# A new order of the attention stages on every engine, with separate orders for fill, steady steps and drain

### What is the reference?

```python
def _L0_attn_ref(x, wq, wk, wv, wo, bo, cw1, ...):      # H = 16 heads of 8, WIN = 7
    Q, K, V = (heads(wq), heads(wk), heads(wv))
    Kp = jnp.pad(K, ((0, 0), (0, 0), (PAD, PAD), (0, 0)))
    Vp = jnp.pad(V, ((0, 0), (0, 0), (PAD, PAD), (0, 0)))
    idx = jnp.arange(l)[:, None] + jnp.arange(WIN)[None, :]
    scores = jnp.einsum('bhld,bhlwd->bhlw', Q, Kp[:, :, idx]) / np.float32(np.sqrt(DH))
    attn = jax.nn.softmax(scores, axis=-1)
    ...
    conn = jax.nn.softmax(cwt, axis=-1)[None, :, None, :]
    fw = attn * conn
    fw = fw / (fw.sum(axis=-1, keepdims=True) + 1e-09)
    out = jnp.einsum('bhlw,bhlwd->bhld', fw, Vp[:, :, idx])
    return out.transpose(0, 2, 1, 3).reshape(b, l, d) @ wo.T + bo

def _L0_ffn_ref(hidden_states, gate_w, gate_b, w1, w3, w2):      # top 2 of 8 experts
    probs = jax.nn.softmax(x @ gate_w + gate_b, axis=-1)
    top_w, top_idx = jax.lax.top_k(probs, TOP_K)
    ...
    h = jax.nn.silu(jnp.einsum('td,edf->tef', x, w1)) * jnp.einsum('td,edf->tef', x, w3)
    out_e = jnp.einsum('tef,efd->ted', h, w2)
    return jnp.einsum('ted,te->td', out_e, combine)

x = x + _L0_attn_ref(_layernorm(x), ...)     # x is (4, 1024, 128)
x = x + _L0_ffn_ref(_layernorm(x), ...)
```

### What does the change do?

The one order that each engine ran for all steps is replaced by three: one for the steps before 0 (FILL), one for steps 0 to 5 (STEADY), one for the rest (DRAIN). In the steady order of VectorE the score products `qk` stand first; before, they stood behind `pvs 0`, `residual`, `ln2` (the first pair) and behind `softmax_a` and `pvs 1` (the second). TensorE's order, ScalarE's and GpSimd's are permuted too, and some stages move to another step (VectorE's `ln1` and GpSimd's `add_bias` earlier, `weights`, `weight_2`, `w_hi_out`, `split_w` and GpSimd's `ln2` later). The stages themselves and their waits are the same.

```diff
--- before.py
+++ after.py
@@ -288,7 +288,9 @@
 
 
 
-        STEPS = range(-6, NC + 2)
+        FILL = range(-9, 0)
+        STEADY = range(6)
+        DRAIN = range(6, NC + 4)
 
         def tile_steps(first, last, stages):
 
@@ -436,19 +438,45 @@
                 nc.gpsimd.tensor_tensor(w_lo[:, m, c, :], w_raw[:, n % 4, :], w_hi[:, m, c, :].bitcast(F32),
                                         ALU.subtract).then_inc(w_split, 1)
 
-            for i in STEPS:
+            for i in FILL:
+                on(weight_2, i - 3)
+                on(split_w, i - 1, 1)
                 on(qk, i + 2, 4)
-                on(add, i, 0)
-                on(ln2, i - 1)
-                on(weigh, i + 1)
+                on(split_w, i - 1, 0)
+                on(ln2, i - 2)
                 on(add, i, 1)
                 on(qk, i + 2, 5)
                 on(qk, i + 2, 6)
-                on(weight_2, i - 2)
+                on(weigh, i + 1)
+                on(add_bias, i + 4)
+                on(add, i, 0)
                 on(ln1, i + 6)
-                on(add_bias, i + 1)
-                on(split_w, i + 1, 0)
-                on(split_w, i + 1, 1)
+            for i in STEADY:
+                on(qk, i + 2, 4)
+                on(ln2, i - 2)
+                on(split_w, i - 1, 0)
+                on(qk, i + 2, 5)
+                on(qk, i + 2, 6)
+                on(add, i, 0)
+                on(weigh, i + 1)
+                on(weight_2, i - 3)
+                on(add_bias, i + 4)
+                on(add, i, 1)
+                on(ln1, i + 6)
+                on(split_w, i - 1, 1)
+            for i in DRAIN:
+                on(ln2, i - 2)
+                on(add, i, 0)
+                on(qk, i + 2, 6)
+                on(qk, i + 2, 4)
+                on(ln1, i + 6)
+                on(qk, i + 2, 5)
+                on(split_w, i - 1, 0)
+                on(weight_2, i - 3)
+                on(weigh, i + 1)
+                on(add, i, 1)
+                on(add_bias, i + 4)
+                on(split_w, i - 1, 1)
 
 
             pool.wait_ge(places_ready, 1)
@@ -583,26 +611,45 @@
                     act.wait_ge(w_loaded[n % 4], 16 * (n // 4 + 1))
                     nc.scalar.copy(w_hi[:, n % 2, n // 2, :], w_raw[:, n % 4, :]).then_inc(w_hi_ready, 1)
 
-            for i in STEPS:
-                on(scoresT_out, i + 1)
-                if i == -1:
-                    exp(0)
+            for i in FILL:
+                on(x2nT_out, i - 2)
+                on(ln1, i + 5)
+                on(exp, i + 1)
+                on(w_hi_out, i)
+                if i == -4:
+                    connect_2()
+                on(gap_out, i - 2)
+                if i == -3:
+                    connect_3()
                 on(qkv_out, i + 4)
-                on(x2nT_out, i - 2)
-                if i >= 0:
-                    on(exp, i + 1)
-                on(ln2, i - 1)
-                on(w_hi_out, i + 1)
-                on(gap_out, i - 2)
                 on(fwT_out, i + 1)
                 on(xnT_out, i + 5)
-                on(ln1, i + 6)
-                if i == -6:
+                on(scoresT_out, i + 2)
+                if i == -9:
                     connect_1()
-                if i == -5:
-                    connect_2()
-                if i == -4:
-                    connect_3()
+                on(ln2, i - 1)
+            for i in STEADY:
+                on(exp, i + 1)
+                on(qkv_out, i + 4)
+                on(ln1, i + 5)
+                on(x2nT_out, i - 2)
+                on(fwT_out, i + 1)
+                on(xnT_out, i + 5)
+                on(scoresT_out, i + 2)
+                on(gap_out, i - 2)
+                on(w_hi_out, i)
+                on(ln2, i - 1)
+            for i in DRAIN:
+                on(scoresT_out, i + 2)
+                on(xnT_out, i + 5)
+                on(exp, i + 1)
+                on(ln1, i + 5)
+                on(x2nT_out, i - 2)
+                on(w_hi_out, i)
+                on(qkv_out, i + 4)
+                on(gap_out, i - 2)
+                on(ln2, i - 1)
+                on(fwT_out, i + 1)
 
 
             act.wait_ge(places_ready, 1)
@@ -808,35 +855,65 @@
                     dve.wait_ge(x2n_ready, c - 1)
                 measure(xs, stats2, moments2[:, c % 2], ln2_stats, c)
 
-            for i in STEPS:
-                on(pvs, i, 0)
+            for i in FILL:
+                on(qk, i + 2, 0)
+                on(gate, i - 2)
                 on(residual, i - 1)
                 on(ln2, i - 1)
-                if i >= 0:
-                    on(qk, i + 2, 0)
+                if i == -6:
+                    connect_1()
+                on(qk, i + 2, 1)
                 on(softmax_a, i + 1)
-                if i < 0:
-                    on(qk, i + 2, 0)
+                on(weights, i - 3)
+                if i == -1:
+                    consts()
+                on(ln1, i + 7)
                 on(pvs, i, 1)
+                if i == -4:
+                    connect_4()
+                on(choices, i - 2)
+                on(pvs, i, 3)
+                if i == -6:
+                    connect_2()
+                if i == -4:
+                    connect_5()
+                if i == -5:
+                    connect_3()
+                on(softmax_b, i + 1)
+                if i == -2:
+                    connect_6()
+                on(pvs, i, 2)
+                on(pvs, i, 0)
+            for i in STEADY:
+                on(qk, i + 2, 0)
                 on(qk, i + 2, 1)
-                on(ln1, i + 6)
+                on(residual, i - 1)
+                on(pvs, i, 0)
+                on(softmax_a, i + 1)
+                on(weights, i - 3)
+                on(pvs, i, 1)
+                on(ln2, i - 1)
                 on(softmax_b, i + 1)
                 on(pvs, i, 2)
+                on(ln1, i + 7)
                 on(gate, i - 2)
                 on(pvs, i, 3)
                 on(choices, i - 2)
-                on(weights, i - 2)
-                if i == -6:
-                    connect_1()
-                if i == -5:
-                    connect_2()
-                if i == -4:
-                    connect_3()
-                    connect_4()
-                if i == -3:
-                    connect_5()
-                    connect_6()
-                    consts()
+            for i in DRAIN:
+                on(weights, i - 3)
+                on(residual, i - 1)
+                on(pvs, i, 0)
+                on(softmax_a, i + 1)
+                on(pvs, i, 1)
+                on(qk, i + 2, 0)
+                on(ln2, i - 1)
+                on(pvs, i, 2)
+                on(qk, i + 2, 1)
+                on(gate, i - 2)
+                on(softmax_b, i + 1)
+                on(pvs, i, 3)
+                on(ln1, i + 7)
+                on(choices, i - 2)
 
 
             dve.wait_ge(counted, 1)
@@ -1042,17 +1119,49 @@
                                             skip_group_check=True)
                 last.then_inc(wo_done, 1)
 
-            for i in STEPS:
+            for i in FILL:
+                on(turn_scores, i + 1)
+                on(spread_pair, i, 2)
+                if i == -2:
+                    turn_conn()
+                if i == -3:
+                    connect()
+                on(out_unit, i, 0)
+                on(project, i + 4)
+                on(spread_pair, i, 1)
+                on(score, i + 2, range(FIRSTS))
+                on(out_unit, i, 2)
+                on(choose, i - 2)
+                on(turn2, i - 2)
                 on(spread_pair, i, 0)
-                if i >= 0:
-                    on(project, i + 4)
+                on(turn_fw, i + 1)
+                on(out_unit, i, 3)
+                on(out_unit, i, 1)
+                on(spread_pair, i, 3)
+                on(turn, i + 5)
+                on(out_unit, i, 4)
+                on(score, i + 2, range(FIRSTS, WIN))
+            for i in STEADY:
+                on(spread_pair, i, 0)
                 on(turn_scores, i + 1)
-                if i < 0:
-                    on(project, i + 4)
-                if i == -4:
-                    connect()
-                if i == -3:
-                    turn_conn()
+                on(score, i + 2, range(FIRSTS))
+                on(spread_pair, i, 1)
+                on(project, i + 4)
+                on(out_unit, i, 0)
+                on(turn2, i - 2)
+                on(spread_pair, i, 2)
+                on(score, i + 2, range(FIRSTS, WIN))
+                on(choose, i - 2)
+                on(out_unit, i, 1)
+                on(spread_pair, i, 3)
+                on(turn_fw, i + 1)
+                on(out_unit, i, 2)
+                on(turn, i + 5)
+                on(out_unit, i, 3)
+                on(out_unit, i, 4)
+            for i in DRAIN:
+                on(spread_pair, i, 0)
+                on(turn_scores, i + 1)
                 on(spread_pair, i, 1)
                 on(turn2, i - 2)
```

(7 more changed lines are left out.)

### What did one profiled run look like?

One profiled execution on the slowest core, in us unless ns is written; L12 is line 12 of the kernel. 1 busy time (PEld: TensorE's weight loads), 2 busy tenths in 40 slices (PEclk: granted clock), 3 DMA queues, 4 the chain that ended last, 5 costly groups with the idle time before them and its releaser, 6 DMA issues.

```text
span 490.6 us, 7822 instructions
## 1 busy us (share of the span) xinstructions
PE 394.5 (80%) x2210; PEld 289.7 (59%) x2210; DVE 262.0 (53%) x770; ACT 207.6 (42%) x440; POOL 283.3 (58%) x321
## 2 busy tenths in 40 slices
PE   6567897897959597872339999999999999999900
PEld 2222453553725264652227888888888888788800
DVE  4465737658282837454974454545445444444335
ACT  3655243524131313123843555555555555555500
POOL 3439849667463735520863766666676766667410
PEclk9898778997595878695557999999999999999965
DMA  5472010020201001001001111111111111111169
GB/s 165 121 210 91 8 43 1 0 66 1 64 1 39 27 25 41 23 22 44 1 7 28 50 45 50 48 46 51 44 48 48 48 50 44 45 44 50 33 205 319
DMA packets 26966, 28.15 MB, mean 57 GB/s; under 512 B 3680, under 2 KB 21472, under 8 KB 26928
## 3 DMA queue, kind: packets, MB, share of 16 engines
q1 hardware_dynamic: 21536, 17.48, 12.2%
q0 software_dynamic: 4544, 9.39, 7.1%
q10 hardware_dynamic: 848, 0.80, 0.6%
HBM read 18.71 MB, written 8.95 MB: 56 GB/s over the span
## 4 chain that ended last, share of the span: by engine, by line
PE 66%; DVE 18%; DMA 5%; issue 5%; POOL 3%; ACT 2%; SPq 1%; ACTq 0%; DVEq 0%; POOLq 0%
PE ps_att L1130 12%; PE ps_att L1040 9%; PE ps_pair L1025 7%; PE ps_fw L1121 6%; PE ps_score L979 4%; DVE attn_mem L726 4%; PE ps_proj L1112 3%; PE ps_pair L1112 3%; PE ps_proj L1114 3%; PE ps_pair L1113 3%; PE ps_proj L1113 3%; PE ps_pair L1114 3%; DVE attn_mem L873 2%; DVE values L795 2%; PE ps_fw L1013 2%
## 5 line engine op out<-in xcount | busy, mean ns | idle before, releaser
L480 POOL DMA_INDIRECT parts<-values,slot_meta x71 | 70.2, 988 | 51.2 <-ACT values L639 50.3
L473 POOL DMA_INDIRECT xn_mem<-token_rows,slot_meta x71 | 69.5, 978 | 27.3 <-issue 21.0
L924 DVE TENSOR_TENSOR soft_b<-soft_a,ps_pair 128x512 f32<-128x512 f32 x71 | 48.8, 688 | 54.1 <-ACT soft_a L626 48.4
L1130 PE MATMUL ps_att<-w_sb,hidT 128*128 x568 | 75.2, 275 | 0.6 <-ACT values L639 0.5
L795 DVE TENSOR_TENSOR values<-ps_pair,attn_mem 128x1024 f32<-128x1024 f32 (+1 forms) x32 | 34.8, 1088 | 69.7 <-PE ps_pair L1025 65.6
L1130 PEld LDWEIGHTS ps_att<-w_sb,hidT 128*128 128x128 f32 x568 | 69.0, 192 | 0.9 <-issue 0.9
L626 ACT ACTIVATE soft_a<-ps_proj 128x512 f32<-128x512 f32 x71 | 42.5, 598 | 45.0 <-PE ps_proj L1114 45.0
L632 ACT COPY hidT<-ps_fw 128x512 f32<-128x512 f32 x71 | 41.6, 586 | 38.4 <-PE ps_fw L1121 38.2
L1040 PEld LDWEIGHTS ps_att<-wo_sb,values 128*128 128x128 f32 x320 | 48.8, 239 | 13.7 <-issue 7.1
L1040 PE MATMUL ps_att<-wo_sb,values 128*128 128x128 f32 x320 | 53.1, 331 | 0.0
L1025 PE MATMUL ps_pair<-fwT,spread 32*128 32x512 f32 x112 | 44.0, 752 | 5.3 <-DVE values L795 5.3
(11 more groups left out here) (142 smaller groups left out, 676.4 us busy)
## 6 DMA issues: line engine op xcount, KB each, us to landing
w_raw_mem<-in_w SPq DMA_DIRECT2D x16, 256.0 KB, 3.6
attn_mem<-parts SPq DMA_DIRECT2D x8, 512.0 KB, 7.4
token_rows<-x2n SPq DMA_DIRECT2D x8, 260.0 KB, 3.6
x_tok<-in_x SPq DMA_DIRECT2D x8, 256.0 KB, 3.5
out_y<-x_tok SPq DMA_DIRECT2D x8, 256.0 KB, 5.3
xn_mem<-token_rows,slot_meta POOLq DMA_INDIRECT x71, 2.6
parts<-values,slot_meta POOLq DMA_INDIRECT x71, 2.3
w_raw_mem<-in_conn ACTq DMA_DIRECT2D x1, 504.9 KB, 4.1
```

The costliest lines, as they stand in the source:

```text
L473: nc.gpsimd.indirect_dma_start(out=xg[r], out_offset=None, in_=token_rows[:, :], in_offset=bass.IndirectOffsetOnAxis(ap=slot_meta[:, s, 0: ...
L480: nc.gpsimd.indirect_dma_start(out=parts[:, :], out_offset=bass.IndirectOffsetOnAxis(ap=slot_meta[:, s, 2:3].bitcast(U32), axis=0), in_=y[ ...
L924: nc.vector.tensor_tensor(hid[:, r % 2, :], sil[:, r % 2, :], ps_up[r % 2], ALU.mult).then_inc(hid_ready, 1)
L1130: last = nc.tensor.matmul(ps_y[:, 0:D], hidT[:, r % 2, j * P:(j + 1) * P], w2_sb[:, bass.ds(e, 1), j, :].rearrange("p a d -> p (a d)"), st ...
```

### How fast was the old version?

| | |
|---|---|
| median of 3 | 493.73 us (492.6 to 496.71) |
| the profiled execution | 492.6 us, span 490.6 us |
| busy: TensorE, weight load | 394.5 us (80%), 289.7 us (59%) |
| busy: GpSimd, VectorE, ScalarE | 283.3 us (58%), 262.0 us (53%), 207.6 us (42%) |
| attention loop | from the start to about 228 us |
| expert stage | from about 257 us |

### Faster or slower?

Run time went down by 11.4%.

| | before | after |
|---|---|---|
| median | 494.94 us (492.60 to 496.71) | 442.28 us (436.32 to 444.86) |
| ratio | | 0.8856, 95% interval 0.8759 to 0.8954 |
| profiled execution, span | 492.6 us, 490.6 us | 436.3 us, 434.4 us |

The time lies under the predicted range of 457 to 491 us.

A forecast was written before the change was run, and what follows sets the result against it. TensorE and its clock were taken as the bound. Six steps at 19 us instead of 22.5 to 23 save 21 to 24 us, fill and drain plus or minus 5 us: 472 us predicted, range 457 to 491.

The forecast's parts named there:

- The gap in front of the score matmuls closes once VectorE makes the products first: Each step, TensorE's 2.6 us idle before the first score matmuls closes with both products (1.20 and 1.85 us) at VectorE's head.
- The value products, now behind the score products, would not become the new wait: Before the second spread: value products wait behind 3.05 us of score products; TensorE idling there was only the way to slower.
- The danger named for the other side: TensorE idles before the second spread, the clock falls in every step, all take 26.8 us, kernel about 515 us; slower 0.13.
- A step becomes TensorE's own work, 17 us, plus small gaps, 18 to 20 us: Six steps from 47 to 185 us: each 18 to 20 us, with VectorE (13.4 us) and GpSimd (14 to 16) under that.
- the 19 of the sum: Step time used for the forecast: six steps at 19 us instead of 22.5 to 23 save 21 to 24 us.
- The new fill and drain are worth plus or minus 5 us: Before and after the steady steps: the new orders move the same work, allowed plus or minus 5 us.
- The expert stage is not touched: From 257 us on: the change leaves the expert stage as it was.

### Why was the prediction wrong: right cause, under half the gain?

**What caused the gain.** In the kernel before, TensorE stood idle 20.9 us in the six steady steps (19.3 us of it waiting for VectorE's score products), and the chip gave it a mean clock of 0.80 there. In the changed kernel it is idle 2.6 us and the clock is 1.00. The six steps went from 137.6 to 93.3 us: 18.3 us are idle time that is gone, 25.9 us are the same matmuls at the higher clock. That the gap drags the clock is shown by a run and not only argued: with the old order kept and the gap merely filled with matmuls of constants, the clock was 0.99 and the kernel took 465.8 us instead of 494.5. (It does not follow that the length of a gap decides: with VectorE's new place for the products alone, no wait was longer than 1.14 us and the clock still fell in two of the six steps.)

**The gap in front of the score matmuls closes once VectorE makes the products first: right.** No wait for VectorE's products is left in the steady steps. With this part alone in the kernel before, it took 464.9 us; with this part alone undone in the changed kernel, 505.3 us. Two sizes in this step were off. The prediction put the gap at 2.6 us in each step; the six measured 2.1 to 4.5 us, 19.3 us in all. And it gave the two products 3.05 us, where they took 2.35 us at the head: its 1.85 us for one of them came from a step in which GpSimd held VectorE up.

**The value products, now behind the score products, would not become the new wait: right.** In the changed kernel the second spread follows without idle time in the six steps. The danger named for the other side, a new gap that keeps the clock down, is real, but for other neighbours: with VectorE's and TensorE's new orders and GpSimd's old one, TensorE waited 24.5 us for GpSimd's score products, the clock was 0.78 and the kernel took 496.1 us, no better than before.

**A step becomes TensorE's own work, 17 us, plus small gaps, 18 to 20 us: this step failed.** The steps took 15.33, 15.33, 16.68, 16.25, 14.87 and 14.88 us, 15.6 on average against the 19 of the sum; six times the difference is 20.7 us, most of the error. Both terms were mis-sized. TensorE's work is 15.1 us a step on average and not 17, which makes 11.3 of the 20.7 us. The 17 us were read from one step at full clock in which every stage runs; the first two steady steps have no expert choice (15.33 us busy), the last two no projection and no transpose of the input (13.57 us busy). And the gaps are 0.4 us a step on average and not the 2 us that make 19 of 17, which is the other 9.4 us: the measured idle time is 0 in four steps and 1.3 us in two. That the gaps closed so far hangs on the new orders of other engines too, which the prediction gave no part in the steady steps. With VectorE's products at the head alone, in the kernel before, 8.5 us of short waits are left and the clock is 0.91; with TensorE's old order put back, in the changed kernel, 13.3 us are left, the clock is 0.90 and the kernel takes 462.2 us. ScalarE's order was not tried by itself.

**The new fill and drain are worth plus or minus 5 us: mis-sized.** The first value product came 5.6 us earlier, at 41.55 us. In the other runs with the new fill it stood at 42.4 to 42.5 us, in those with the old fill and no other change on GpSimd at 46.6 to 46.9, so this goes with the fill's order; which stage of it is the cause was not tried. The step behind the steady ones fell from 19.28 to 12.97 us, 4.6 of these 6.3 us in TensorE's busy time, as its clock rose from 0.73 to 1.00. That is the same cause as in the steady steps, but the prediction had this step under its plus or minus 5 and gave it no gain. The two make 11.9 us, where the sum had 0 and allowed 5.

**The expert stage is not touched: right.** From the last step of the attention on, both take 286.5 us.

**On the clock.** The kernel before had a gap of 2.1 to 4.5 us in each of the six steps and a mean clock of 0.80; with the gaps filled by matmuls of constants it was 0.99. The Trainium skill, in "TensorE: Matmul & The Clock Gate", section "HAM oscillation — how this bites in real kernels", describes loops in which a recurring wait of TensorE throws its clock back in every pass. The trace agrees in five of the six steps, which ran at 0.68 to 0.92; the third stayed at 1.00.

**What stays open.** With VectorE's, TensorE's and part of GpSimd's new order the kernel took 474.9 us, the whole change 442.3. About 4 us of that 32.7 are the fill; how the rest divides between ScalarE's order, the rest of GpSimd's and VectorE's other moves was not taken apart.

### What carries over to other kernels?

Where TensorE bounds a loop and its clock is below 1.00, count a gap at the price of the clock as well: list the steps at full clock and at the lower one, and take as the new step the busy time at full clock of that very step, with the stages that it really has. A quick test of how much the clock is worth is to fill the gap with matmuls of constants, with nothing else changed. And do not expect one engine's new order to bring its share alone: asking earlier for one input makes its producer's place in another engine's order the next gap, as the 31 us lost by adding TensorE's order without GpSimd's show (496.1 instead of 464.9 us).

### What did the runs show of the hardware?

The clock did not come back as soon as TensorE was busy again. In the kernel before, after an idle gap of 2.59 us, it worked for 16 us without idle time at half the clock, 1.2 GHz (length, then TensorE's busy time, the clock third from the right):

```profile
117.93:134.00 16.07, 16.07 (x57) 9.39 (x58) 5.20 (x19) 2.58 (x8) 7.97 (x8) 0.50 0.20 49
```

An equal gap of 2.59 us one step earlier had left the clock at 1.00, so in this kernel the length of one gap alone did not decide. Nor was a long gap needed. With VectorE's products alone moved to the head, no wait in the six steps was longer than 1.14 us, and yet the same eight matmuls ran at full clock after one wait and at about half of it after a shorter one:

```profile
121.43 1.16 PE L1042 MATMUL ps_att<-wo_sb,values 128*128 128x128 f32 x8 [1.06 <-POOL values L426]
...
138.66 2.08 PE L1042 MATMUL ps_att<-wo_sb,values 128*128 128x128 f32 x8 [0.88 <-POOL values L426]
```

Nor did the total decide: 10.7 us of idle time in the six steps went with a clock of 0.81 (VectorE's, TensorE's and part of GpSimd's new order), 13.3 us with 0.90 (the changed kernel with TensorE's old order).

VectorE and GpSimd hold each other up where both multiply or add SBUF tensors. In the timeline of the kernel before, a VectorE score product (L726) began at 96.47 us, while a GpSimd product (L395) was under way, and took 1.85 us; the GpSimd sum (L426) that began beside it took 2.27 us:

```profile
96.11 1.13 POOL L395 TENSOR_TENSOR soft_b<-soft_a,conn 128x448 f32<-128x448 f32 x1 [0.19 <-ACT soft_a L555]
...
97.19 2.27 POOL L426 TENSOR_TENSOR values<-values 128x512 f32<-128x512 f32 x1
```

Elsewhere the same product took 1.20 us on VectorE and the same sum 1.27 us on GpSimd. At 48.33 us the product began first: it kept its 1.22 us, and the sum that began at 48.49 us took 2.18 us. So in these rows the one that began second is the one that takes longer. In the changed kernel they mostly miss each other (mean 1.27 us for the products, 1.51 before; 1.27 for the sums, 1.70 before). The Trainium skill, in "GPSIMD Engine Reference", section "1. Specifications", says that GpSimd's way into SBUF is shared with VectorE and contended by VectorE instructions with two SBUF inputs. The trace agrees: the value products, which read one input from PSUM, stayed at 1.19 to 1.23 us, also beside such a sum (1.23 us at 107.72 us in the changed kernel, the sum 1.26 us).
